# A graph network's layer 2 in one walk over the edges with a running maximum, edge parts from layer 1's walk, and PSUM sums in all walks

## The chip, the cores and the metric

The kernel runs on one core of one Trainium2 chip. The metric is the device time of one execution in microseconds. Before the change it is 6164.02 us, the median of three runs (6161.44 to 6171.49).

## What is computed

Four graph layers on 6250 nodes of 256 features and 100000 edges, sorted by their target node. Each layer adds to x something made from `h = relu(layernorm(x))`. Layer 0 takes its rows for the first 6250 edges only; the other three go over all edges. Cut to that:

```python
# layer 1: a sum over the edges of each target
out = segment_sum((h @ W)[src] * (dis[src] * dis[dst])[:, None], dst)

# layer 2 (8 heads of 32), xn = layernorm(h)
q, k, v = xn @ Wq + bq, xn @ Wk + bk, xn @ Wv + bv
ep = edge_attr @ We + be                       # 32 a edge, the same for all heads
scores = einsum(q[dst], k[src] + ep) * scale * edge_weight
ex = exp(scores - segment_max(scores, dst)[dst])
out = segment_sum(ex / segment_sum(ex, dst)[dst] * v[src], dst)
# then @ Wo, a residual, layernorm and a feed-forward with gelu

# layer 3 (8 heads of 32)
xp = h @ W
alpha = leaky_relu(a_src[src] + a_dst[dst] + a_edge, 0.2)
ea = exp(alpha - segment_max(alpha, dst)[dst])
out = segment_sum(ea / segment_sum(ea, dst)[dst] * xp[src], dst)
```

## The kernel before

**Steps.** The edges are cut into tiles of 128 and the nodes into 49 tiles of 128. A step is one edge tile with one node tile that it reaches: NS = 832 steps. `walk_tables` works out, for each step s, the node tile `step_j`, the first edge `step_base`, the source node of each of its 128 edges (`src`), the target's place in the node tile (`drel`), the edge weight, and a mask `neg`. `run_flags` writes to DRAM where a target's run of edges begins and ends (`k.runs`).

**A walk** goes over all steps. GpSimd gathers 128 rows of a table by `src` with one indirect DMA a step (L666, L877, L1113). A selection matrix `sel` (128 x 128, one where an edge's target is this node) is made by comparing `iota` with `drel`. TensorE multiplies `sel` with the gathered (and weighted) rows, which sums them by node. There are four such walks:

- Layer 1, `aggregate(..., False)`, L629 to L741: gathers rows of 256 floats, L666. VectorE makes `sel` one step at a time (L676). TensorE sums into one of four PSUM banks, by node tile, with accumulation (L704). After each step ScalarE copies the bank of the node tile before to `acc` (L728) and clears a bank for the one to come (L713).
- Layer 2's scores, `layer2_scores`, L845: gathers keys of 256 floats (L877); SyncE loads the step's edge features (L893). ScalarE makes `sel` (L961, L972). TensorE transposes `sel` and the features (L936, L937), multiplies the transposed `sel` with the queries of the node tile (L949) and the features with We and layer 3's folded edge weights (L951); ScalarE takes out the parts (L979, L980). VectorE adds edge part and key (L907), multiplies by the query (L915) and sums by head (L921).
- Layer 2's softmax, `segment_softmax`, L1379: not a walk but one stage over the whole table of scores, with scans over 6656 elements and transposes both ways.
- Layer 2's sums, `aggregate(..., True)`: as in layer 1 with rows of 264 floats (32 values and a one for each head), weighted on VectorE by the exponentials (L680).
- Layer 3, `layer3_edges`, L1027: one walk, in groups of 16 steps, with a running maximum. The logits of a group are transposed so that edges run along a row; scans find each run's maximum, and a small chain carries it from group to group (functions `maxima`, L1124 to L1229). A target whose run began in an earlier group gets the old sum multiplied by a factor (`scaled`, L1236). VectorE weights one step at a time (L1246), TensorE sums a step alone (L1285), and VectorE adds this to what it has for the node tile (`cur`, L1262); ScalarE stores it to `acc` (L1371).

**Order.** Each engine's queue runs in order. Work of step s on an engine is put at a tick; a lag in ticks is written by hand for each kind of work (`body(it, u)` with `a = u - LAG`), and the loop is unrolled 16 or 32 times. In layer 3 the weighting is 32 ticks behind the gather, with a ring of 32 gathered rows; in the other walks the ring has 8. Stages are separated: all engines end one before the next begins.

**PSUM and queries.** In layer 2's scores the queries lie in `acc`; in its sums the results go there. The softmax uses `acc` too. The node rows x stay in SBUF as `xr` throughout.

Of the kernel before, what the change touches and what calls it, by code (L numbers as in the profile page):

```python
# [33 lines left out]
BANKS = 4  # L34
CH = P // H
# [5 lines left out]
RW = P + 3  # L41
KT = D // P
# [63 lines left out]
def walk_tables(nc, k, src, dst, ew, x, xr):  # L106
    with ExitStack() as c:
# [3 lines left out]
        same_i = sb("same_i", [P, NS], I32)  # L111
        bank_i = sb("bank_i", [1, 2, NS], I32)
        places = sb("places", [1, 4, NS], I32)
# [47 lines left out]
        s_places, s_kept = sem("places"), sem("kept")  # L161
# [4 lines left out]
        with nc.Block() as block:  # L166
            @block.sync
            def _(sp):
# [26 lines left out]
                sp.dma_start(k.step_base[0:1, :], k.ij.ap()[0:1, 0:NS]).then_inc(s_ijback, 16)  # L195
                sp.dma_start(k.step_j[0:1, :], k.ij.ap()[1:2, 0:NS]).then_inc(s_ijback, 16)
                sp.dma_start(same_i[:, :], k.ij.ap()[1:2, 0:NS].to_broadcast([P, NS])).then_inc(s_ijback, 16)
# [17 lines left out]
                sp.wait_ge(s_places, 1)  # L215
                sp.dma_start(k.places.ap(), places[:, :, :]).then_inc(s_kept, 16)
                sp.dma_start(lo_next[:, :], k.lod.ap()[1:NPAD + 1].rearrange("(t p) -> t p", p=P)).then_inc(s_lon, 16)
                sp.wait_ge(s_kept, 16)
                sp.wait_ge(s_key0, 16)
# [90 lines left out]
            def _(dve):  # L310
# [48 lines left out]
                v(nc.vector.tensor_tensor(k.same[:, 1:NS], same_i[:, 1:NS], same_i[:, 0:NS - 1], ALU.is_equal))  # L359
                v(nc.vector.memset(k.same[:, 0:1], 0.0))  # L360

                j = k.step_j[0:1, :]
                v(nc.vector.tensor_scalar(bank_i[:, 0, :], j, 2.0, None, ALU.add))
                v(nc.vector.tensor_scalar(bank_i[:, 1, :], j, 3.0, None, ALU.add))
                bank = lambda out, a: nc.vector.tensor_scalar(out, a, BANKS - 1, 9, ALU.bitwise_and,
                                                              ALU.logical_shift_left)
                v(bank(places[:, 0, :], j))
                v(bank(places[:, 1, :], bank_i[:, 0, :]))
                v(bank(places[:, 2, :], bank_i[:, 1, :]))
                v(nc.vector.tensor_scalar(bank_i[:, 0, :], j, -1.0, 0.0, ALU.add, ALU.max))  # L370
                v(nc.vector.tensor_scalar(places[:, 3, :], bank_i[:, 0, :], float(AW), None, ALU.mult))
                dve.sem_inc(s_places, 1)

                for c0 in range(0, NT + NC, NC):
# [470 lines left out]
def layer2_scores(nc, k, keys, queries, we, ef):  # L845
# [137 lines left out]
    for n in range(R):  # L983
        k.seen[n] += 16 * (NS // R)
# [1102 lines left out]
```

## Time and profile before

| | us |
|---|---|
| Median of three runs | 6164.02 |
| The profiled execution | 6183.61 |
| Its span, first to last instruction | 6181.8 |
| Mean granted TensorE clock (share of 2.4 GHz) | 0.752 |
| TensorE busy | 4730.6 (77%) |
| VectorE busy | 3659.6 (59%) |
| GpSimd busy | 3509.9 (57%) |
| ScalarE busy | 2937.5 (48%) |

PE is TensorE's matmuls, PEld its weight loads, DVE is VectorE, ACT ScalarE, POOL GpSimd and SP SyncE. An fp32 matmul is recorded as two instructions. Shares over the whole span say little here, since the kernel is a sequence of stages with different limits; the rows below are therefore taken stage by stage. The end of a matmul is modelled, so a busy TensorE need not be one at its peak. "<-" names what ended an idle time; "issue" is time in which the engine waited for nothing that the profile shows.

### The profile page before, as it was taken

The page shows a single profiled execution, that of the slowest core. Times are in us where ns is not written, and L with a number is a line of the kernel's source. Part 1 is how long each engine was busy: PE and PEld are TensorE (multiplying, and loading weights), DVE is VectorE, ACT ScalarE, POOL GpSimd, SP SyncE. Part 2 cuts the span into 40 slices and gives each one's busy share as a digit, 9 for nine tenths or more (in the row PEclk, how much of TensorE's full clock was granted, in tenths as well). Part 3 has the DMA queues.
Part 4 walks back from the last instruction along what each step waited for, and adds up shares of the span by engine and source line. Part 5 has one row for each costly group of instructions (what it writes and reads, how often), then busy time and mean ns, then how long its engine had stood idle before and what let it go on. Part 6 is the DMA issues. An engine that isn't in the chain of part 4 may idle for free. (4 is left out here: it accounts for less than half of the span.)

```text
span 6181.8 us, 117467 instructions
## 1 busy us (share of the span) xinstructions
PE 4730.6 (77%) x18536; PEld 2897.2 (47%) x18537; DVE 3659.6 (59%) x10669; ACT 2937.5 (48%) x9852; POOL 3509.9 (57%) x3702
## 2 busy tenths in 40 slices
PE   0216999988488888887078888885997899999990
PEld 0113333333176666665033333334996555555650
DVE  6343333333557888887455555555322788888789
ACT  2214555555327888886045555553333333333333
POOL 2063777777306777776057777773000766666655
PEclk9957555556599999999556666667998777777775
DMA  4322333333124444444134444330001333333331
GB/s 126 86 56 79 105 105 105 105 105 105 52 78 123 131 131 131 131 131 137 19 82 109 108 108 109 108 106 17 0 0 61 103 96 97 97 94 98 94 81 44
DMA packets 381893, 564.73 MB, mean 91 GB/s; under 512 B 197294, under 2 KB 269196, under 8 KB 381543
## 3 DMA queue, kind: packets, MB, share of 16 engines
q0 software_dynamic: 168144, 464.55, 27.2%
q1 hardware_dynamic: 213658, 99.26, 6.3%
q14 instruction: 70, 0.57, 0.0%
q8 instruction: 21, 0.34, 0.0%
HBM read 516.98 MB, written 48.12 MB: 91 GB/s over the span
## 5 line engine op out<-in xcount | busy, mean ns | idle before, releaser
L1113 POOL DMA_INDIRECT le_got<-t_xp,srct x832 | 822.0, 988 | 840.3 <-POOLq L1877 431.1
L728 ACT ACTIVATE acc<-p_ag_sum x1664 | 643.0, 386 | 979.2 <-PE p_ag_sum L704 934.8
L704 PE MATMUL p_ag_sum<-p_ag_got,p_ag_sel 128*128 128x256 f32 x1664 | 944.7, 681 | 103.0 <-DMA p_ag_got<-t,srct 63.9
L704 PE MATMUL p_ag_sum<-p_ag_wgt,p_ag_sel 128*128 128x264 f32 x1664 | 896.5, 643 | 151.8 <-DVE p_ag_wgt L680 133.1
L676 DVE TENSOR_SCALAR p_ag_sel<-iota,drel 128x128 f32<-128x128 f32 x1664 | 577.6, 347 | 705.9 <-PE p_ag_sum L704 697.2
L877 POOL DMA_INDIRECT sc_got<-t_k,srct x832 | 788.6, 948 | 253.3 <-issue 237.3
L666 POOL DMA_INDIRECT p_ag_got<-t,srct x832 | 786.8, 946 | 253.5 <-issue 229.1
L666 POOL DMA_INDIRECT p_ag_got<-t_v,srct x832 | 786.6, 945 | 253.5 <-issue 202.9
L1285 PE MATMUL le_pa<-le_wgt,le_sel 128*128 128x264 f32 x1664 | 750.2, 546 | 17.0 <-DVE le_wgt L1246 6.4
L704 PEld LDWEIGHTS p_ag_sum<-p_ag_got,p_ag_sel 128*128 128x128 f32 x1664 | 398.2, 297 | 649.1 <-issue 649.0
L704 PEld LDWEIGHTS p_ag_sum<-p_ag_wgt,p_ag_sel 128*128 128x128 f32 x1664 | 368.0, 275 | 679.8 <-issue 679.1
L680 DVE TENSOR_TENSOR p_ag_wgt<-p_ag_got,edge 128x264 f32<-128x264 f32 x832 | 360.8, 434 | 509.1 <-DMA p_ag_got<-t_v,srct 508.9
L949 PE MATMUL sc_q<-acc,sc_tr 128*128 x1664 | 575.6, 428 | 104.5 <-issue 44.2
L713 ACT ACTIVATE p_ag_sum<-p_ag_zeros 128x256 f32 (+3 forms) x1672 | 645.1, 386 | 3.3 <-POOL p_ag_zeros L662 3.3
L907 DVE TENSOR_TENSOR sc_prod<-sc_got,sc_ep 128x256 f32<-128x256 f32 x832 | 353.9, 425 | 147.2 <-DMA sc_got<-t_k,srct 53.6
L1371 ACT ACTIVATE acc<-le_cur 128x264 f32 x832 | 350.2, 421 | 165.7 <-DVE le_cur L1262 79.5
L1360 ACT ACTIVATE le_tr<-le_pt 128x512 bf16<-128x512 f32 x208 | 124.2, 597 | 630.1 <-PE le_pt L1304 630.1
L968 ACT ACTIVATE sc_tr<-sc_t 128x256 f32<-128x256 f32 x832 | 318.8, 383 | 178.8 <-PE sc_t L937 149.6
L1285 PEld LDWEIGHTS le_pa<-le_wgt,le_sel 128*128 128x128 f32 x1664 | 333.9, 249 | 98.2 <-issue 35.4
L949 PEld LDWEIGHTS sc_q<-acc,sc_tr 128*128 128x128 f32 x1664 | 248.5, 188 | 274.2 <-issue 263.0
L1262 DVE SCALAR_TENSOR_TENSOR le_cur<-le_cur,same,le_pa 128x264 f32<-128x264 f32 x780 | 370.3, 475 | 0.4 <-issue 0.3
L1246 DVE TENSOR_TENSOR le_wgt<-le_got,le_ex 128x264 f32<-128x264 f32 x832 | 349.9, 421 | 10.4 <-ACT le_ex L1354 9.3
(315 smaller groups left out, 7998.7 us busy)
## 6 DMA issues: line engine op xcount, KB each, us to landing
sc_ef<-in_edge_attr_dram SPq DMA_DIRECT2D x832, 32.0 KB
p_ag_got<-t,srct POOLq DMA_INDIRECT x832
sc_got<-t_k,srct POOLq DMA_INDIRECT x832
p_ag_got<-t_v,srct POOLq DMA_INDIRECT x832
le_got<-t_xp,srct POOLq DMA_INDIRECT x832
t_v<-p_pj_b SPq DMA_DIRECT2D x49, 132.0 KB, 1.7
t_xp<-p_pj_b SPq DMA_DIRECT2D x49, 132.0 KB, 1.7
t<-p_pj_b SPq DMA_DIRECT2D x49, 130.0 KB, 3.0
```

The lines of the kernel that those rows point to most:

```text
L666: pool.indirect_dma_start(got[:, t % R, :], None, table, bass.IndirectOffsetOnAxis(k.src[:, t:t + 1], 0)).then_inc(s_got[t % R], 16)
L676: last = nc.vector.tensor_scalar(sel[:, u % W, :], k.iota[:, :], k.drel[:, ds(t, 1)], None, ALU.is_equal)
L680: last = nc.vector.tensor_tensor(wgt[:, u % W, :].rearrange("p (h c) -> p h c", h=H), got[:, u % R, :].rearrange("p (h c) -> p h c", h=H), ...
L704: nc.tensor.matmul(banks[:, ds(own, width)], sel[:, u % W, :], rhs, start=False, stop=True, skip_group_check=True).then_inc(s_mm, 1)
L713: clear = lambda at: nc.scalar.activation(banks[:, at], zeros[:, 0:width], ACT.Copy).then_inc(s_clear, 1)
L728: nc.scalar.activation(k.acc[:, ds(at[1][u % 4], width)], banks[:, ds(at[0][u % 4], width)], ACT.Copy).then_inc(s_acc, 1)
L877: pool.indirect_dma_start(got[:, t % R, :], None, keys, bass.IndirectOffsetOnAxis(k.src[:, t:t + 1], 0)).then_inc(s_got[t % R], 16)
L907: nc.vector.tensor_tensor(heads(prod[:, a % W, :]), heads(got[:, a % R, :]), epr[:, a % W, :].unsqueeze(1).to_broadcast([P, H, C]), ALU.ad ...
L949: nc.tensor.matmul(pq[r % W][:, 0:D], tr[:, r % 2, 0:P], queries[:, ds(j[0][r % 4] * D, D)], start=True, stop=True)
L1113: pool.indirect_dma_start(got[:, t % U, :], None, table, bass.IndirectOffsetOnAxis(k.src[:, t:t + 1], 0)).then_inc(s_got[t % U // G], 16)
L1262: nc.vector.scalar_tensor_tensor(out=cur[:, r % 4, :], in0=before, scalar=k.same[:, ds(s, 1)], in1=pa[r % 4][:, 0:AW], op0=ALU.mult, op1=A ...
L1285: nc.tensor.matmul(pa[u % 4][:, 0:AW], sel[:, u, :], wgt[:, u % 4, :], start=True, stop=True).then_inc(s_mm, 1)
```

## The change

- `layer2_scores`, `segment_softmax` and the second `aggregate` go. In their place `attention_edges` does layer 2 in one walk with the running maximum of layer 3. The same function, with other logits, takes the place of `layer3_edges`.
- Keys and values stand in one table `t_kv` (256 + 264 floats a row), gathered at once. The queries lie in `acc` at the place to which the tile's sum will later go.
- `layer1_edges` takes the place of the first `aggregate`. Beside layer 1's sums it loads the edge features, transposes two steps of them at a time, multiplies them with We and the folded weights for two steps at a time, and stores the results to DRAM (`ep_dram`, `ae_dram`) by group; layers 2 and 3 load them by group.
- The elementwise work on VectorE is done for four steps (a quad) in one instruction: `sel`, the weighting, key plus edge part, the head sums; the product with the queries for two.
- Both attention walks sum in the four PSUM banks, as layer 1 does. At the start of a group VectorE multiplies the current bank by the factor `fac`, which needs every matmul before it to be done.
- The factor is made with a diagonal and a selection `sel0` (8 partitions) in place of two small matmuls and a row of one partition.
- Layer 2's walk uses `xr` for its buffers: x is stored to DRAM ahead of layer 2's projections and loaded after the walk.
- `walk_tables` makes the bank and slot numbers in SBUF (`k.steps`) and `k.first`, the first target of each group; `same` goes.

The diff's core:

```diff
-def aggregate(nc, tag, k, table, weights):
+def layer1_edges(nc, k, table, we, be_row, ef):
...
+                    if u % 4 == 0 and live(it, u, U, NS):
+                        wait(dve, s_mm, t - 4)
+                        nc.vector.tensor_tensor(
+                            sel[:, u % 8:u % 8 + 4, :], k.iota[:, :].unsqueeze(1).to_broadcast([P, 4, P]),
+                            k.drel[:, ds(t, 4)].unsqueeze(2).to_broadcast([P, 4, P]), ALU.is_equal).then_inc(s_sel, 1)
...
+                        for m in range(2):
+                            last = nc.tensor.matmul(pw[n][:, m * 2 * EW:(m + 1) * 2 * EW], eft[:, n, m * P:(m + 1) * P], we,
+                                                    start=True, stop=True)
...
-def layer2_scores(nc, k, keys, queries, we, ef):
...
-def layer3_edges(nc, k, table, a_dst):
+def attention_edges(nc, tag, k, table, first, a_dst, room):
+    U, LAG = 2 * G, 36
...
+        got = sb("got", [P, U, first + AW])
...
+                nc.gpsimd.memset(zeros[:, :], 0.0).then_inc(s_zero, 1)
                 for t in range(NS):
-                    if t % G == 0 and t >= 2 * G:
-                        pool.wait_ge(s_stat, stat(t // G - 2, "add_src"))
-                    if t >= U:
-                        pool.wait_ge(s_rhs, t - U + 1)
+                    if t % 4 == 0 and t >= U:
+                        pool.wait_ge(s_wgt, (t - U) // 4 + 1)
                     pool.indirect_dma_start(got[:, t % U, :], None, table,
...
                 def body(it, u):
+                    if g := group(it, u, 2, 2):
+                        b, par, pair = g
+                        s = b * G
+                        at = offsets(nc, k.steps[OWN:OWN + 1, ds(s, 1)], mybir.EngineType.DVE, (BANKS - 1) * 512)[0]
+                        dve.wait_ge(s_stat, stat(b, "fac"))
+                        wait(dve, s_mm, s)
+                        dve.wait_ge(s_clear, s + (BANKS - 1))
+                        bank = by_head(banks[:, ds(at, AW)])
+                        nc.vector.tensor_tensor(bank, bank, fac[:, :].unsqueeze(2).to_broadcast([P, H, C1]), ALU.mult
+                                                ).then_inc(s_scaled, 1)
+                    if q := quad(it, u, U + 2):
+                        f, slot, t = q
+                        if slot % G == 0:
+                            dve.wait_ge(s_ex, it * 2 + (u - 2) // G - 1)
+                        wait(dve, s_mm, t - 4)
                         nc.vector.tensor_tensor(
...
-                        nc.vector.scalar_tensor_tensor(out=cur[:, r % 4, :], in0=before, scalar=k.same[:, ds(s, 1)],
-                                                       in1=pa[r % 4][:, 0:AW], op0=ALU.mult,
-                                                       op1=ALU.add).then_inc(s_cur, 1)
...
+                    if scored and (q := quad(it, u, 9)):
+                        f, slot, t = q
+                        arrived(it, u - 9)
...
+                    a = u - U - 3
                     if live(it, a, U, NS):
...
+                        pe.wait_ge(s_wgt, it * QB + a // 4 + 1)
+                        pe.wait_ge(s_clear, t + (BANKS - 1))
+                        if a % G == 0:
+                            pe.wait_ge(s_scaled, it * 2 + a // G + 1)
+                        nc.tensor.matmul(banks[:, ds(own_bank[0][a % 4], AW)], sel[:, a % U, :], wgt[:, a % 8, :],
+                                         start=False, stop=True, skip_group_check=True).then_inc(s_mm, 1)
...
+                        wait(act, s_mm, s)
                         wait(act, s_acc, s)
+                        nc.scalar.activation(k.acc[:, ds(at[1][r % 4], AW)], banks[:, ds(at[0][r % 4], AW)], ACT.Copy
+                                             ).then_inc(s_acc, 1)
+                        act.wait_ge(s_clear, s + BANKS)
+                        clear(ds(at[2][r % 4], AW))
...
-def segment_softmax(nc, tag, k):
...
+            with nc.Block() as block:
+                @block.sync
+                def _(sp):
+                    sp.dma_start(k.x_dram.ap(), xrv).then_inc(s_keep, 16)
...
+        attention_edges(nc, "e2", k, t_kv, D, None, xrv)
+        load(nc, "ldx", [(xrv, k.x_dram.ap())])
```

Where the two attention walks place their work, in ticks behind the gather of a step: `sel` and its transposes 6, ScalarE's copy of them 7, queries (or layer 3's target logits) 8 and 9, key plus edge part 9, product 10 and 11, head sums 12 (all for quads); the maximum of a group at ticks 24 to 33 after its first step, the bank product and the weighting 34, the sum matmul 35, copy and clear 36.

## Rows read from the trace of the kernel before

**Rows 1.** Busy times by stage: start:end, length, engines, PEclk, DMA share, GB/s.
```profile
573.00:1619.00 1046.00, 944.65 (x1664) 398.22 (x1664) 341.35 (x829) 547.78 (x1668) 786.66 (x832) 0.55 0.36 104
1619.00:1868.00 249.00, 151.91 (x704) 124.77 (x704) 139.31 (x459) 54.07 (x100) 0.92 (x3) 0.78 0.17 56
1868.00:2921.00 1053.00, 924.28 (x4992) 694.22 (x4992) 902.19 (x2498) 856.38 (x4160) 789.18 (x834) 0.99 0.48 130
2921.00:3127.00 206.00, 18.50 (x104) 17.23 (x104) 104.34 (x29) 16.23 (x27) 0.04 (x1) 0.54 0.18 33
3127.00:4173.00 1046.00, 896.51 (x1664) 368.03 (x1664) 531.36 (x1664) 561.47 (x1669) 786.84 (x833) 0.63 0.40 108
4173.00:4770.00 597.00, 506.34 (x3266) 457.93 (x3266) 202.24 (x518) 225.79 (x692) 71.48 (x98) 0.92 0.05 17
4770.00:6037.00 1267.00, 1150.47 (x5512) 739.56 (x5512) 1029.41 (x3699) 471.31 (x1145) 821.96 (x832) 0.75 0.36 94
```
**Rows 2.** Groups by line, the gathers: count, busy us, mean ns, idle before, releaser.
```profile
L877 POOL DMA_INDIRECT sc_got<-t_k,srct x832 | 788.6, 948 | 253.3 <-issue 237.3 <-DVE sc_prod L907 15.8
L666 POOL DMA_INDIRECT p_ag_got<-t_v,srct x832 | 786.6, 945 | 253.5 <-issue 202.9 <-DVE p_ag_wgt L680 50.6
L1113 POOL DMA_INDIRECT le_got<-t_xp,srct x832 | 822.0, 988 | 840.3 <-POOLq L1877 431.1 <-DVE le_wgt L1246 251.4 <-issue 132.4
```
**Rows 3.** Groups by line, VectorE's work for each step.
```profile
L907 DVE TENSOR_TENSOR sc_prod<-sc_got,sc_ep 128x256 f32<-128x256 f32 x832 | 353.9, 425 | 147.2 <-DMA sc_got<-t_k,srct 53.6 <-issue 33.5 <-ACT sc_ep L980 26.2
L915 DVE TENSOR_TENSOR sc_prod<-sc_prod,sc_q 128x256 f32<-128x256 f32 x832 | 344.9, 415 | 0.0
L921 DVE TENSOR_REDUCE edge<-sc_prod 128x256 f32 x816 | 337.3, 413 | 0.0
L676 DVE TENSOR_SCALAR p_ag_sel<-iota,drel 128x128 f32<-128x128 f32 x1664 | 577.6, 347 | 705.9 <-PE p_ag_sum L704 697.2 <-PEq L560 4.0 <-PEq L1410 1.1
L1262 DVE SCALAR_TENSOR_TENSOR le_cur<-le_cur,same,le_pa 128x264 f32<-128x264 f32 x780 | 370.3, 475 | 0.4 <-issue 0.3
L1270 DVE TENSOR_SCALAR le_sel<-iota,drel 128x128 f32<-128x128 f32 x832 | 237.8, 288 | 64.9 <-PE le_pa L1285 61.6
```
**Rows 4.** Groups by line, VectorE on longer rows.
```profile
L1470 DVE TENSOR_TENSOR p_sm_per<-p_sm_per,p_sm_p 128x512 f32<-128x512 f32 x13 | 8.2, 684 | 1.9 <-PE p_sm_p L1487 1.8
L1007 DVE TENSOR_TENSOR rf_f<-rf_k 104x1024 f32<-104x1024 f32 x1 | 1.2, 1227 | 7.5 <-DMA rf_k<-keys 7.5
L1012 DVE TENSOR_REDUCE rf_f<-rf_f 104x8 f32<-104x1024 f32 x1 | 1.2, 1221 | 0.0
```
**Rows 5.** Groups by line, layer 3's maximum: 3 of its 23 operations for each group.
```profile
L1203 DVE TENSOR_TENSOR_SCAN le_mx<-le_flags,le_init,le_run 128x128 f32<-128x128 f32 x52 | 24.9, 479 | 0.0
L1160 DVE TENSOR_TENSOR_SCAN le_part<-le_flags,le_pb 128x128 f32<-128x128 f32 x52 | 21.9, 421 | 68.5 <-PE le_pb L1289 68.5
L1177 DVE COPY le_chain<-le_chain 8x1 f32<-8x1 f32 x52 | 6.8, 131 | 0.0
```
**Rows 6.** A group by line (high clock), then layer 3's instructions by time (low clock).
```profile
L1758 PE MATMUL ff_o<-wf2t,acc 128*128 128x256 f32 x784 | 178.8, 382 | 3.0 <-DVE y L1731 3.0
...
5313.51 1.23 PE L1285 MATMUL le_pa<-le_wgt,le_sel 128*128 128x264 f32 x2
5314.53 0.42 PE L1304 MATMUL le_pt<-ident,le_sel 128*128 128x128 f32 x1
5314.74 1.09 PE L1285 MATMUL le_pa<-le_wgt,le_sel 128*128 128x264 f32 x2
```
**Rows 7.** Groups by line, ScalarE's clearing of a bank and copy of transposes.
```profile
L713 ACT ACTIVATE p_ag_sum<-p_ag_zeros 128x264 f32 x832 | 324.1, 390 | 0.0
L1360 ACT ACTIVATE le_tr<-le_pt 128x512 bf16<-128x512 f32 x208 | 124.2, 597 | 630.1 <-PE le_pt L1304 630.1
```
**Rows 8.** Busy times, eight us each, while x is first loaded (columns as rows 1).
```profile
72.00:80.00 8.00, 0.00 (x0) 0.00 (x0) 7.46 (x10) 4.79 (x6) 0.00 (x0) 1.00 1.07 350
80.00:88.00 8.00, 0.00 (x0) 0.00 (x0) 7.47 (x10) 6.85 (x8) 3.78 (x4) 1.00 1.09 355
```

More of the change, by code:

```diff
@@ L358, in _ @@
                 dve.wait_ge(s_ijback, 48)
[L359 to L372, printed above, removed]
+                bank = lambda row: nc.vector.tensor_scalar(row, row, BANKS - 1, 9, ALU.bitwise_and, ALU.logical_shift_left)
+                own, clear, last, slot = (k.steps[n:n + 1, :] for n in (OWN, CLEAR, LAST, SLOT))
+                v(nc.vector.tensor_scalar(own, all_j[OWN:OWN + 1, :], 0.0, None, ALU.add))
+                v(nc.vector.tensor_scalar(clear, all_j[CLEAR:CLEAR + 1, :], 2.0, None, ALU.add))
+                v(nc.vector.tensor_scalar(last, all_j[LAST:LAST + 1, :], 3.0, None, ALU.add))
+                v(nc.vector.tensor_scalar(slot, all_j[SLOT:SLOT + 1, :], float(AW), None, ALU.mult))
+                for row in (own, clear, last):
+                    v(bank(row))
                 for c0 in range(0, NT + NC, NC):
@@ L1080, in layer3_edges @@
+        s_init = sem("sinit")
+        STATS = (["weighted"] if scored else ["add_src", "add_edge", "ones", "leaky"]) + [
+            "cols_f", "mask", "scan", "scan_b", "cols", "heads", "carry", "chain", "chain_b", "sel0", "ini", "init", "run",
+            "whole", "rise", "diag", "subtract", "fac"]
+        MOVES = ["logits", "tails", "starts", "maxima", "factor"]
         stat = lambda b, name: b * len(STATS) + STATS.index(name) + 1
@@ L1340, in _ @@
+                    if g := group(it, u, 15, 1):
+                        pe.wait_ge(s_stat, stat(g[0], "subtract"))
+                        wait(pe, s_scaled, g[0])
+                        nc.tensor.matmul(px[:, 192:192 + H], sel0[:, :], diag[:, :], start=True, stop=True).then_inc(s_pe, 1)
+                ticks(pe, NS, U, LAG, body, 2)
             @block.scalar
             def _(act):
-                act_j = [None]
-                def body(it, u):
+                clear = lambda at: nc.scalar.activation(banks[:, at], zeros[:, :], ACT.Copy).then_inc(s_clear, 1)
@@ new lines, in _ @@
+                act.wait_ge(s_zero, 1)
+                for n in range(BANKS):
+                    clear(slice(n * 512, n * 512 + AW))
+                act.wait_ge(s_clear, BANKS)
+                at = [None, None, None]
+                def body(it, u):
+                    if q := quad(it, u, 7):
+                        f, slot, t = q
+                        act.wait_ge(s_tr, f + 1)
+                        wait(act, s_q, f * 2 - 2)
+                        nc.scalar.activation(tr[:, slot // 4 % 2, :], pt[:, :], ACT.Copy).then_inc(s_cp, 1)
```

916 lines of the change are left out of this document (367 added, 549 removed).

## The prediction

> **What bounds the kernel now.** I read first the busy times by stage [rows 1]. Four stages walk the 832 steps: layer 1 (573 to 1619 us), layer 2's scores (1868 to 2921), layer 2's sums (3127 to 4173) and layer 3 (4770 to 6037). The first three take 1046, 1053 and 1046 us though their other engines carry different loads, so one thing paces them. The grouped rows name it: a gather costs GpSimd 946 ns, and about 0.30 us pass before the next [rows 2], together 1.25 us; 832 x 1.25 = 1040 us. Layer 3 is another matter: 1267 us, 1.52 us a step, with GpSimd idle 251 us on VectorE's product. There VectorE is busy 1029 us and TensorE 1150 us at a mean clock of 0.75. Between scores and sums lie 206 us of softmax in which the gathers rest.
>
> VectorE's instructions overlap a little in the records: the three of the scores add up to 353.9 + 344.9 + 832 x 0.413 = 1042 us [rows 3], while the stage shows 902 us busy for 2498 of them [rows 1], so 56 ns of each lie under its neighbour; in layer 3 it is 72 ns. I use 65 ns.
>
> **Removed.** Layer 2's three stages and the 12 or so us of storing edge parts inside them: 4173 - 1868 = 2305 us [rows 1].
>
> **Added: layer 2's single walk.** It has one gather a step of 520 floats in place of two. GpSimd's price did not move between 256 and 264 floats [rows 2], so its floor stays at 1040 us. No row shows 520 floats; the bounds are 1.25 us a step (price by row count) and 2 x 0.946 + 0.30 = 2.19 us (price by bytes). I take the first, since a 3% wider row cost nothing. For the transfer: 104 GB/s took a DMA share of 0.36 [rows 1], so 289 GB/s would be all of it, and 128 x 2080 bytes take at least 0.92 us. It hides.
>
> VectorE now works four steps at a time. Single instructions give 1227 ns for a two-input operation on 1024 elements, 1221 ns for a reduction of 1024, 684 ns for 512 from PSUM [rows 4]; slope 1.06 ns an element, so 1056 elements take 1260 ns. Per four steps: weighting 1260, key plus edge part 1227, product with the query 2 x 684, head sums 1221, selection matrix (512 elements) about 684: 5760 ns, times 208 = 1198 us. Each of 52 groups adds the running maximum. In layer 3 today this is 23 instructions with 6.01 us a group (312.6 us in all, the dearest and the cheapest in [rows 5]). Layer 2 drops four that make layer 3's logits (1.10 us), and both lose `drop` and `fac_row` (0.36); it gains the weight, `sel0` and `diag` (0.74, at the price of operations of the same width): 5.29 us, 275 us in all. So 1473 us for 1248 + 1040 instructions, less 65 ns each: **1325 us busy**, above the gather floor. VectorE sets the pace: 1.59 us a step before it waits.
>
> The waits are not in today's trace. New is one on VectorE's own queue: at each group it must multiply a PSUM bank by the factor, after TensorE has finished the matmul of the step before. Behind it on VectorE's queue stand the next weighting, and so the gathers. To see what is late I lay out TensorE's quad. At the high clock a 256-column pair takes about 2 x 0.228 us (178.8 us for 784 instructions [rows 6]), at the low one a 264-column pair with a transpose 1.10 to 1.23 us [rows 6]. Per quad at the high clock: four transposes 0.6, four query pairs 1.9, four sum pairs 1.9, maximum work 0.6: 5.0 us, of VectorE's 6.4. But a sum matmul waits for a cleared bank, and ScalarE copies and clears one at 390 ns each [rows 7], in one queue with the 597 ns copy of the transposes: TensorE waits up to 1.5 us a quad. Its last sum matmul then ends some 5.6 us after the selection matrix; VectorE is there after 3.0 to 3.5. That is a 2 to 2.5 us stall a group, plus short ones on the maximum's matmuls (today 68.5 us for the first of them alone [rows 5]): 4.5 us a group, 235 us. Bounds: 75 us if TensorE is ahead everywhere, 400 us if each of the seven hand-overs costs 1 us. Fill and drain (36 ticks of lag) 30 us. Sum 1590, and 10 us for spells at the low clock: **1600 us**, 1.92 us a step.
>
> **The clock** decides whether TensorE stays under this. Levels are 1.2 and 2.4 GHz; the granted mean was 0.55 and 0.63 in the walks with one 256- or 264-column pair a step, 0.75 in layer 3 and 0.99 in the scores, with a pair, two transposes and a small pair [rows 1]. The stage with the most matmul work a step was the one that kept the high level. The new walk does two pairs, a transpose and the maximum's small matmuls in some 1.9 us, nearest to the scores; I expect a mean of 0.9 or more, and layer 3's 0.75 as the other end (rival B).
>
> **Layer 1.** The edge-feature work comes beside a gather-bound walk: per quad two transposes, four 80-column matmuls, and three small VectorE operations. TensorE already shows 945 us busy of 1046 at 0.55 [rows 1]. At the low clock the additions cost about 0.3 us a step, taking it to 1.2 to 1.5 us, while the mean clock should rise to about layer 3's. I charge 0.03 us a step: **+24 us**; bounds +5 (the scores carried the same feature loads for 7 us more [rows 1]) and +90 (low half the time). SyncE's stores wait 28 ticks behind; the next feature loads are queued behind them, which costs nothing at that lag. The setup (loads, fold) moves from before the scores to before this walk, 6 us either way, plus a second half: +2.
>
> **Layer 3.** VectorE loses the accumulate (475 ns, 832 times) and `scaled`, gains the bank product; the selection matrix falls from 288 ns to 171 a step: 208 x (1260 + 684) + 52 x 6110 ns = 722 us, less overlap 105 = 617 us. It is off the path. Next is GpSimd's 1040 us, or TensorE, which at the low clock needs near 1.4 us a step (sum pair 0.9, transposes 0.2, small ones 0.3). At 1.25 and 1.45 half and half, with 30 us to fill and drain, **1150 us**, a gain of 117; bounds 1070 and 1230.
>
> Here a rule of the Trainium skill speaks against the change. The 128-element selection compare took 288 to 347 ns as a single-source operation [rows 3]; the new form has two tensor inputs. By VectorE: DVE Perf Modes, "Mode 2x_2P", a single-source fp32 operation does two results a cycle and a two-tensor one cannot, so by the page the new form streams at half the rate. The 512-element row at 684 ns, 171 a step, outweighs this. SBUF — State Buffer, "Who interferes with whom", adds that the two-port mode locks GpSimd out; the selection rows' spread fits that, and gathers of layer 3 at 988 against 946 ns, though no row here separates it.
>
> **Small terms.** x is stored under the projections and read back alone: 6.4 MB at 350 GB/s [rows 8] is 18 us, with latency and issue **+22**. Its store may delay the tables' stores in the 249 us stage: +2. First-edge row in the prologue: +3 (two more dependent transfers, partly beside others).
>
> **Sum** against the profiled span: 6181.8 - 2305 + 1600 + 22 + 24 + 2 - 117 + 2 + 3 = 5413; the execution took 1.8 us more than its span: 5415. The median of the runs is 0.3% under the profiled one (6164.0 to 6183.6), so **5400 us**.
>
> **Rivals.**
> A. TensorE runs ahead and the stalls are small: layer 2's walk 1325 + 75 + 30 = 1430, layer 3 1070, layer 1 +5. For it: the scores ran TensorE at 0.99 with 89% busy. Against it: ScalarE's queue. Gives 5400 - 170 - 80 - 19 = 5130 us, 5230 if only layer 2's part comes.
> B. TensorE becomes layer 2's bound, at the low clock part of the time: 0.88 + 0.85 + 0.2 + 0.2 = 2.1 to 2.2 us a step, 1800 us; layer 1 +60, layer 3 1200. Layer 3 today, where TensorE is busy 91% at 0.75, speaks for it. 5400 + 200 + 36 + 50 = 5690; half of it 5550.
> C. The wide gather costs by bytes, or its landing comes too late: VectorE's first use is 7 ticks after the slot is freed, 12 us today's rate, against 4 x 1.25 plus a landing. At 2.19 us a step: 1822 + 20, 5640 us.
> D. Slower than before. Every matmul at the low clock with nothing overlapped, because sum matmul, clear, copy and query take turns on three queues: 1.22 + 1.22 + 0.42 + 0.3 us on TensorE and 0.4 of ScalarE a step, above 3.5 us, layer 2 at 2960 and layer 1 at +200: about 6930 us. It decides from the point at which layer 2's walk exceeds 2305 + 64 = 2369 us, 2.85 us a step. Against it: in the scores the same sort of turns (transposes, copy, matmul, VectorE) held 1.25 us a step.
>
> **Chances.** Forecast (5300 to 5480) 0.50; A 0.17; B 0.18; C 0.10; D 0.03; the rest, between or beyond, 0.02. The range 5190 to 5650 leaves out half of A, the full form of B and D. Every case but D is far beyond 0.2%, about what a measurement of this kernel can tell from no change: faster 0.97, same 0.005, slower 0.025.
>
> **What would show it.** Layer 2's walk as one stage of near 1600 us, VectorE busy 80 to 85% there, its largest idle time before the bank product, released by TensorE; the quad weighting near 1260 ns; the gather at 946 ns with GpSimd waiting for the weighting; clock above 0.85. Layer 3 near 1150 with GpSimd seldom waiting; layer 1 under 1080. Wrong if the gather is dearer than 1.0 us, if VectorE's idle time in layer 2 is under 100 or over 450 us, or if the clock there is below 0.8.

## The result, and the profile after

The changed kernel took **6338.01 us** (median of four runs, 6335.32 to 6339.37), the kernel before 6164.34 us in the same comparison (6161.44 to 6171.49): ratio 1.0279, 95% interval 1.0262 to 1.0297. It is 2.8% slower; the forecast was 5400 us. The profiled execution spans 6337.5 us, 155.7 more than before.

Busy times by stage of after, columns as in [rows 1]: layer 1's walk, layer 2's walk, the load of x, layer 3's walk.

```profile
573.00:1624.00 1051.00, 764.60 (x2912) 484.49 (x2912) 295.38 (x831) 534.44 (x1665) 791.70 (x831) 0.91 0.54 146
1868.00:3829.00 1961.00, 1373.80 (x4576) 889.65 (x4576) 1347.48 (x2289) 658.16 (x1982) 836.85 (x833) 0.80 0.45 122
3829.00:3850.00 21.00, 0.00 (x0) 0.00 (x0) 0.00 (x0) 0.00 (x0) 0.00 (x0) 0.56 0.76 307
4448.00:6192.00 1744.00, 1319.08 (x5408) 804.24 (x5408) 661.26 (x1614) 652.03 (x1982) 803.70 (x833) 0.51 0.26 69
```

Layer 2 now takes 1961 + 21 us in place of 2305, a gain of 323. Layer 1's walk is 5 us longer, the stage behind it 5 us shorter. **Layer 3's walk, to which little seemed to be done, went from 1267 to 1746 us by the same stage limits (4447 to 6193): +479.** These are the whole difference: -323 + 5 - 5 + 479 = 156. In layer 3 VectorE is busy 661 us of 1744, GpSimd 804 and TensorE 1319. TensorE's granted clock there is 0.51; in layer 3 of before it was 0.75 [rows 1]. No engine is full.

The groups that answer to [rows 2], [rows 4] and [rows 6], by line:

```profile
L1023 POOL DMA_INDIRECT e_got<-t_kv,srct x832 | 836.5, 1005 | 1073.5 <-DVE xr L1176 880.4 <-issue 193.1
L1023 POOL DMA_INDIRECT e_got<-t_xp,srct x832 | 803.4, 966 | 898.4 <-DVE le_room L1176 689.7 <-issue 208.7
L1237 PE MATMUL e_sum<-xr 128*128 128x264 f32 x1664 | 687.6, 504 | 131.1 <-ACT e_sum L1295 75.8 <-issue 52.4 <-DVE xr L1176 2.3
L1237 PE MATMUL e_sum<-le_room 128*128 128x264 f32 x1664 | 971.7, 688 | 126.8 <-ACT e_sum L1295 85.8 <-issue 19.6 <-DVE le_room L1176 18.2
L1176 DVE TENSOR_TENSOR xr<-e_got,e_ex 128x1056 f32<-128x1056 f32 x208 | 260.0, 1250 | 4.8 <-PE e_sum L1237 4.8
L1215 DVE TENSOR_TENSOR le_room<-iota,drel 128x512 f32<-128x512 f32 x208 | 143.0, 689 | 315.7 <-PE e_sum L1237 314.3
```

The single instructions cost what was forecast: the quad weighting 1250 ns (forecast 1260), the quad selection 689 (684). The wide gather is 1005 ns in the mean with a median of 946, and a gather of 256 floats took 945 to 948 in the mean [rows 2]: twice the bytes did not double it. What grew is the half of a sum pair in layer 3, 688 ns against 546 in this group of before (single pairs of it are in [rows 6]), and waiting:

```profile
L1285 PE MATMUL le_pa<-le_wgt,le_sel 128*128 128x264 f32 x1664 | 750.2, 546 | 17.0 <-DVE le_wgt L1246 6.4
```

The largest waits of VectorE and, in layer 3, of TensorE (total, times, longest):

```profile
DVE e_sum L1168 <- PE e_sum L1237: 527.5, 102, 7.7
DVE le_room L1215 <- PE e_sum L1237: 314.3, 100, 5.8
```
```profile
PE e_pt L1245 <- DVE le_room L1215: 277.8, 204, 7.2
```

Each of VectorE and TensorE waits for the other. The timeline shows it, over the start of a group in layer 3 (start us, us, engine, line; in brackets idle time before and what ended it):

```profile
5317.85 1.23 PE L1237 MATMUL e_sum<-le_room 128*128 128x264 f32 x2
5319.37 0.44 DVE L1168 TENSOR_TENSOR e_sum<-e_sum,e_fac 128x264 f32 x1 [4.64 <-PE e_sum L1237]
5319.72 1.25 DVE L1176 TENSOR_TENSOR le_room<-e_got,e_ex 128x1056 f32<-128x1056 f32 x1
5320.89 0.68 DVE L1215 TENSOR_TENSOR le_room<-iota,drel 128x512 f32<-128x512 f32 x1
5321.24 1.15 POOL L1023 DMA_INDIRECT e_got<-t_xp,srct  x1 [6.45 <-DVE le_room L1176]
...
5321.63 1.11 PE L1245 MATMUL e_pt<-ident,le_room 128*128 128x128 f32 x4 [2.55 <-DVE le_room L1215]
...
5322.87 0.60 ACT L1308 ACTIVATE e_tr<-e_pt 128x512 bf16<-128x512 f32 x1 [5.21 <-PE e_pt L1245]
...
5327.07 1.23 PE L1237 MATMUL e_sum<-le_room 128*128 128x264 f32 x2
...
5328.45 0.69 DVE L1215 TENSOR_TENSOR le_room<-iota,drel 128x512 f32<-128x512 f32 x1 [5.71 <-PE e_sum L1237]
...
5329.20 1.11 PE L1245 MATMUL e_pt<-ident,le_room 128*128 128x128 f32 x4 [0.90 <-DVE le_room L1215]
```

The last sum matmul of a tick ends; only then may VectorE make the selection matrix (L1215), because its 32-slot ring is reused by the quad 32 steps on and the wait `s_mm >= t - U + 4` at lag 6 asks for a matmul that TensorE issues in the **same tick** (lag U + 3). TensorE's next instruction is the transposes of that matrix. So once a quad, TensorE stands still for a full turn of VectorE; once a group the bank product and the weighting stand in the turn as well. ScalarE waits for the transposes with its next clears queued behind. And every sum pair here takes 1.23 us, the low level of the clock.

**Theories.** T1: the selection matrix' wait makes VectorE and TensorE take turns. T2: the bank product's wait does, once a group. T3: the low clock itself is the cause and not only an effect. T1 and T2 wait for the same matmul, so they may hide each other. A later one, the queue theory: ScalarE's copy of the transposes stands ahead of the clears and holds them back.

### The profile page after: what moved, and what is told of

Same layout as the page of the kernel before. It is cut to its first block and busy times, and to the rows that moved or that the text cites. A ratio compares the mean times of both kernels' runs of the same rounds, so it can differ in the third digit from the quotient of the medians.

```text
span 6337.5 us, 96907 instructions
## 1 busy us (share of the span) xinstructions
PE 4258.8 (67%) x17496; PEld 2861.9 (45%) x17497; DVE 3054.7 (48%) x6686; ACT 2330.5 (37%) x6815; POOL 2758.4 (44%) x2869
## 5 line engine op out<-in xcount | busy, mean ns | idle before, releaser
L1023 POOL DMA_INDIRECT e_got<-t_kv,srct x832 | 836.5, 1005 | 1073.5 <-DVE xr L1176 880.4
L1023 POOL DMA_INDIRECT e_got<-t_xp,srct x832 | 803.4, 966 | 898.4 <-DVE le_room L1176 689.7
L1237 PE MATMUL e_sum<-le_room 128*128 128x264 f32 x1664 | 971.7, 688 | 126.8 <-ACT e_sum L1295 85.8
L661 POOL DMA_INDIRECT l_got<-t,srct x832 | 792.6, 953 | 253.6 <-PE l_sum L725 173.7
L725 PE MATMUL l_sum<-l_got,l_sel 128*128 128x256 f32 x1664 | 628.3, 468 | 298.9 <-DMA l_got<-t,srct 264.6
L1329 ACT ACTIVATE acc<-e_sum x1664 | 643.1, 387 | 481.8 <-issue 290.7
L1237 PE MATMUL e_sum<-xr 128*128 128x264 f32 x1664 | 687.6, 504 | 131.1 <-ACT e_sum L1295 75.8
L1295 ACT ACTIVATE e_sum<-e_zeros 128x264 f32 (+1 forms) x1672 | 659.9, 395 | 22.2 <-POOL e_zeros L1019 20.9
L1263 PE MATMUL e_pq<-acc,xr 128*128 x1664 | 579.7, 484 | 24.2 <-issue 19.4
L1237 PEld LDWEIGHTS e_sum<-le_room 128*128 128x128 f32 x1664 | 418.1, 310 | 249.1 <-issue 229.4
L1245 PE MATMUL e_pt<-ident,xr 128*128 128x128 f32 x832 | 159.0, 321 | 387.8 <-DVE xr L1215 387.8
```

What stands on the lines that cost most here:

```text
L661: pool.indirect_dma_start(got[:, t % R, :], None, table, bass.IndirectOffsetOnAxis(k.src[:, t:t + 1], 0)).then_inc(s_got[t % R], 16)
L725: nc.tensor.matmul(banks[:, ds(at[0][u % 4], D)], sel[:, u % 8, :], got[:, u % R, :], start=False, stop=True, skip_group_check=True).then_ ...
L1023: pool.indirect_dma_start(got[:, t % U, :], None, table, bass.IndirectOffsetOnAxis(k.src[:, t:t + 1], 0)).then_inc(s_got[t % U // 4], 16)
L1237: nc.tensor.matmul(banks[:, ds(own_bank[0][a % 4], AW)], sel[:, a % U, :], wgt[:, a % 8, :], start=False, stop=True, skip_group_check=True ...
L1245: last = nc.tensor.transpose(pt[:, n * P:(n + 1) * P], sel[:, slot + n, :], k.ident[:, :])
L1263: last = nc.tensor.matmul(pq[:, 2 * n * D // 2:2 * n * D // 2 + D], one_hot, k.acc[:, ds(tile + AW, D)], start=True, stop=True)
```

## The experiments

The times are medians; walks and clocks come from the one execution that was profiled, cut at the first and last instruction on the PSUM banks. "Before" in these comparisons had medians of 6168 to 6177 us.

| kernel | us | layer 2's walk, clock | layer 3's walk, clock |
|---|---|---|---|
| after | 6338 | 1961, 0.80 | 1744, 0.51 |
| e1 old layer 3 | 5860 | 1959, 0.81 | 1263, 0.77 |
| e2 selection twice | 6327 | 1994, 0.78 | 1698, 0.57 |
| e3 no bank product | 6103 | 1818, 0.84 | 1657, 0.51 |
| e4 bank product late | 6191 | 1871, 0.83 | 1690, 0.51 |
| e5 TensorE filled | 6217 | 1964 | 1618, 0.81 |
| e6 both cures | 5694 | 1638, 0.87 | 1433, 0.61 |
| e7 twice, no product (one run) | 5855 | 1700, 0.86 | 1523, 0.60 |
| e8 e4 + old layer 3 | 5761 | 1872 | 1265, 0.77 |
| e9 e6 + old layer 3 | 5606 | 1638, 0.88 | 1345, 0.72 |
| e10 e6, filled | 5847 | 1638, 0.86 | 1568, 0.82 |
| e11 turn later | 6164 | 1835, 0.83 | 1702, 0.57 |
| e12 turn later, copy last | **5502** | 1611, 0.86 | 1262, 0.70 |
| e13 e6, copy last | 5553 | 1658, 0.82 | 1266, 0.78 |
| e14 e12 + old layer 3 | 5515 | 1610, 0.86 | 1270, 0.76 |
| e15 copy last alone | 6005 | 1784, 0.87 | 1592, 0.60 |
| e16 e12, product early | 5610 | 1682, 0.86 | 1304, 0.74 |

**e1: is it layer 3's own order?** `layer3_edges` and `k.same` are those of before.

```diff
-                attention_edges(nc, "e3", k, t_xp, 0, a_parts, room[:, :])
+            layer3_edges(nc, k, t_xp, a_parts)
```

> Layer 3 keeps the walk of before (per-step selection, accumulation on VectorE in SBUF); layer 1 and layer 2 are those of after. All theories say that layer 3 takes its 1267 us again in place of 1746: 6338 - 479 = 5860 us, faster than both kernels. If the lower clock of layer 3 were inherited from the longer layer-2 walk ahead of it and not made by layer 3's own order, the old walk would also be slow here: above 1500 us, total above 6090.

5859.63 us, ratio to before 0.9497 (0.9481 to 0.9513); the walk 1263 us at 0.77. The 479 us are made in layer 3's new walk and nowhere else, and layers 1 and 2 of the change alone make the kernel 5% faster.

**e2, e3, e4: one hand-over at a time.** In e2 `sum_sel` is made right before the weighting, and the sum matmuls use it:

```diff
-        sel = part_of_room(U, P)
+        sel, sum_sel = part_of_room(8, P), part_of_room(8, P)
...
-                        wait(dve, s_mm, t - U + 4)
+                        wait(dve, s_tr, f - 1)
```

In e3 the block `if g := group(it, u, 2, 2)` is left out with TensorE's waits on `s_scaled` (one of them becomes a wait for the factor). In e4 the whole block moves down:

```diff
                 def body(it, u):
-                    if g := group(it, u, 2, 2):
...
+                    if g := group(it, u, 2, 2):
...
                     if q := quad(it, u, 6):
                         f, slot, t = q
                         wait(dve, s_mm, t - U + 4)
```

> The selection matrix is made a second time beside the weighting (691 ns a quad more on VectorE, 144 us a walk), and each copy has a ring of 8 slots. The early copy then waits only for transposes, no longer for the sum matmuls of the quad weighted four ticks before (idle 314 us in layer 3, 74 us in layer 2). Theory T1 (this wait makes VectorE and TensorE take turns): layer 3 1746 - 300 = 1450 us, layer 2 about -74 + 144 = +0 to +70 us, total about 6050 to 6110. Theory T3 (TensorE at its low clock is the bound in layer 3, 6.3 us busy of 8.4 a quad, and its waits are for other things): layer 3 falls by less than 100, total 6300 to 6400.

> Leaves out the multiplication of the PSUM bank by the factor, and the waits for it, in both walks, so sums over a rise of the maximum are not rescaled; the factor itself is still computed. Theory T2 (the hand-over TensorE, VectorE, TensorE at each group is the loss): its 528 us idle and 46 us of work go, both walks together 400 to 550 us shorter, total about 5800 to 5940. Theory T1: the same matmul is awaited in the same tick by the selection matrix, so the wait only moves there: less than 200 us, total 6140 to 6300.

> The bank product is issued behind the weighting and the key product of its tick instead of ahead of them, right before the selection matrix, which waits for the same matmul. The wait of 5.1 us a group is then covered by 1.26 us (layer 3) or 1.26 + 0.68 us (layer 2) of VectorE's work. T2: 104 groups by 1.3 to 1.9 us: 130 to 200 us shorter, total 6140 to 6210. Rival: TensorE is held as long as before by the product itself and only the idle time moves: 6300 to 6340.

e2 6326.83 us (1.0248, 1.023 to 1.0265): 11 less than after, next to nothing. T1 alone was expected to give 230 to 290 us. e3 6102.60 us (0.988, 0.9863 to 0.9896): 235, about half of what T2 promised. e4 6191.31 us (1.0026, 1.0015 to 1.0038): 147, as T2 said, for the mere place of one instruction in the queue. In e2 TensorE still waits for the early selection, though this no longer waits for it:

```profile
PE e_pt L1249 <- DVE le_room L1218: 260.9, 135, 7.2
```

204 waits became 135, but longer ones. By the order of the code, the early selection stands behind the second selection and the weighting of its tick, and once a group behind the bank product with its wait too. Neither theory holds alone.

**e5: the clock.** Four matmuls a quad with results that nothing reads go where TensorE stands waiting.

```diff
+                        wait(pe, s_cp, f)
+                        for _ in range(0 if scored else 4):
+                            nc.tensor.matmul(pt[:, 0:P], k.ident[:, :], k.ident[:, :], start=True, stop=True)
                         pe.wait_ge(s_sel, f + 1)
-                        wait(pe, s_cp, f)
```

> In layer 3's walk four more 128x128 matmuls a quad, with results that nothing reads, are issued on TensorE where it now stands waiting for the selection matrix (1.65 us a quad). Theory T3 (the walk is slow because TensorE, left idle between turns, is granted 0.51 of its clock and a sum pair takes 1.24 us): the clock rises to 0.75 or more, a sum pair to 0.9 us or less, the walk from 1744 to 1500 us or less, total 6100 or less. Rival (the clock is a symptom; turns and counts set the time): the clock moves little, the extra 208 x 4 x 0.43 = 350 us lie partly in the wait, and the walk is unchanged or up to 100 us longer, total 6330 to 6450.

6216.96 us (1.0073, 1.0052 to 1.0093). More work made the walk 126 us shorter. TensorE's instructions there:

```profile
L1237 PE MATMUL e_sum<-le_room 128*128 128x264 f32 x1663 | 726.6, 528 | 171.9 <-ACT e_sum L1297 126.6 <-issue 28.7 <-DVE le_room L1176 7.3
L1244 PE MATMUL e_pt<-ident 128*128 128x128 f32 x1664 | 300.6, 341 | 6.2 <-PEq L1720 6.2
```

The clock went from 0.51 to 0.81, as T3 said, and half a pair from 688 to 528 ns, but the gain is half of what it promised (244 or more). The Trainium skill (TensorE: Matmul & The Clock Gate, "Part 1: The HAM clock gate") says that the clock depends on how busy the array has been recently; by that, the trace agrees, with 0.51 before and 0.81 after the idle time was filled. The busy share of a stage does not tell the clock, though: layer 1's walk was granted 0.55 with TensorE busy 90% in before, and 0.91 at 73% in after. That a lower clock and the turns then feed each other (longer matmuls, a longer wait for VectorE, more idle time) is the likely reading; e5 shows only the step from filled idle time to a higher clock and a shorter walk.

**e6, e7: both hand-overs.** e6 is e2 with `sel` one tick sooner (lag 5) and the bank product last in its tick; e7 is e2 and e3 together.

> The selection matrix is made twice as in e2, the early one a tick sooner, and the bank product is issued last in its tick, so that neither holds back the weighting nor the transposes. If T1 and T2 are one mechanism (each alone is hidden behind the other, since both wait for the same matmul of the same tick), the gain is larger than the sum of e2 (-11) and e4 (-147): layer 3 to 1500 us or less, layer 2 to 1800 or less, total 5950 or less. If they are independent: -147 - 11 = 6180 us. If T3 alone counts: about 6150 to 6200, with the clock of layer 3 still near 0.5.

> Selection matrix twice as in e2, and the bank product left out with its waits as in e3 (sums over a rise of the maximum are not rescaled). What is left is the cost of the other hand-overs, the clears and the clock. T1 and T2 as one mechanism: about 5850 us, layer 3 below 1450. Independent: 6338 - 11 - 235 = 6090 us.

e6 **5694.20 us** (0.9222, 0.9202 to 0.9241): 644 less than after, four times the 158 that e2 and e4 gave apart. That comparison is not clean, since e6 also makes the selection a tick sooner, which neither e2 nor e4 did. e7 has nothing but the edits of e2 and e3: it took 5855 in its one run, 483 less, against 11 + 235 = 246 apart. The difference is far beyond the spread of runs, so T1 and T2 hide each other, as two waits for one matmul would. e6 keeps the product and still beats e7, which drops it, by 161 us. What goes with this is TensorE's wait for the selection in layer 3, 99.9 us in e7 and 7.8 in e6, where it is made a tick sooner: the place in the queue matters more than the work. VectorE in e6's layer 2 is busy 1454 us of 1638, near its bound.

**e8, e9, e10: combinations.**

> Layer 3 of before, layers 1 and 2 of after with the bank product issued late as in e4. The two edits lie in different walks, so their gains add: 5860 (e1) less the 90 us of layer 2 in e4 (1961 to 1871) = 5770 us. If the walks depended on each other through the clock, more than 40 us off that.

> e6's layer 2 (selection matrix twice, bank product last in its tick) and layer 3 of before. The walks are independent: 5694 (e6) + 1263 - 1433 (layer 3 of e1 less that of e6) = 5525 us.

> e6 and in layer 3 the four unused matmuls a quad of e5. In e6 layer 3 takes 1433 us with TensorE 1204 us busy at a clock of 0.61. T3 (the clock is what remains): clock 0.8 or more, TensorE's own work at 0.65 of a sum pair's 1.24 us, layer 3 down to 1250 to 1330 us, total 5520 to 5600. Rival (TensorE now waits so little, 229 us, that the added 208 x 4 x 0.34 = 280 us lie on its path): layer 3 at 1430 or more, total 5690 to 5850.

e8 5761.10 us (0.9337, 0.9317 to 0.9357): the walks add up, within 10 us. e9 5605.75 us (0.9088, 0.9063 to 0.9112), 81 more than the sum. Its old layer 3 takes 1345 us, with one new entry among the waits:

```profile
DVE le_wgt L1571 <- issue: 77.1, 23, 3.7
```

23 stops of 3.35 us, some 51 us (32 steps, a pass of the loop) apart, with nothing that the profile shows to wait for; the same code in e1, e8 and e14 has none (the last section has more on them).

e10 5846.81 us (0.9482, 0.9455 to 0.9509) is *slower* than e6 by 153, with the clock at 0.82. Filling paid 126 us when TensorE had 425 us of idle time to put it in, and cost 135 when it had 229: the clock saved 1664 x 140 ns = 233 us of sum matmuls, the fill took 310, and the waits for clears rose by 84 (90.4 to 173.9). The rival's range held. T3 is a part of the loss, and filling is not a cure.

**e11, e12: without a second selection.** e11: the transposes and all behind them one tick later, so that TensorE has a sum matmul to do in VectorE's turn; bank product as in e4, the copy at lag 8. The first diff shows VectorE's product and TensorE's transposes and queries. e12: besides, ScalarE's block of the copy, which stood first in its body, comes behind the clear (second diff).

```diff
-                        if scored and (q := quad(it, u, 10 + m)):
+                        if scored and (q := quad(it, u, 11 + m)):
...
-                    if q := quad(it, u, 6):
+                    if q := quad(it, u, 7):
...
-                        if q := quad(it, u, 8 + m):
+                        if q := quad(it, u, 9 + m):
```
```diff
-                    if q := quad(it, u, 8):
...
                         clear(ds(at[2][r % 4], AW))
+                    if q := quad(it, u, 8):
+                        act.wait_ge(s_tr, f + 1)
+                        wait(act, s_q, f * 2 - 2)
+                        nc.scalar.activation(tr[:, slot // 4 % 2, :], pt[:, :], ACT.Copy).then_inc(s_cp, 1)
```

> One selection matrix as in after, the bank product before it as in e4, but TensorE's transposes, their copy, the query matmuls and the product with the query come one tick later: TensorE has one more sum matmul to do while VectorE makes the selection matrix, and VectorE's wait for the same tick's matmul stays. If the loss is that TensorE stands still during VectorE's turn (1.65 us a quad): about the gain of e6 without its 144 us of second selection, layer 2 near 1650, layer 3 near 1500, total 5700 to 5850. If it is VectorE's standing still: no better than e4, 6190 us.

> e11 with one order changed on ScalarE's queue: the copy of the transposes comes behind the copy-out and the clear of its tick, not ahead of them. In e11 TensorE no longer waits for the selection matrix but 296 us (layer 3) and 452 us (layer 2) for a cleared bank, while ScalarE stands in front of the clears waiting for transposes. If that queue is the new wait: both walks lose most of it, layer 2 near 1550, layer 3 near 1500, total 5650 to 5800. If ScalarE's clears are late for another reason (the count of copy-outs and clears, 2 x 0.39 us a step): no change, 6100 to 6170.

e11 6163.77 us (0.9993, 0.998 to 1.0006): only 28 less than e4, where 340 or more were expected. By its number the rival (VectorE's standing still) did better; e12 will show why it is not the reason. TensorE's wait moved. In e11's layer 3, and then layer 2, it waits for

```profile
PE e_sum L1237 <- ACT e_sum L1295: 296.2, 207, 2.4
```
```profile
PE e_sum L1237 <- ACT e_sum L1295: 451.9, 204, 5.1
```

where the wait for the selection is 7.8 and 13.4 us. L1295 is the clear of a bank. ScalarE copies the transposes first in its tick, and stands before the clears until they come (here 3.85 us):

```profile
5001.88 1.08 PE L1237 MATMUL e_sum<-le_room 128*128 128x264 f32 x2
...
5002.20 0.60 ACT L1308 ACTIVATE e_tr<-e_pt 128x512 bf16<-128x512 f32 x1 [3.85 <-PE e_pt L1245]
5004.00 0.39 ACT L1329 ACTIVATE acc<-e_sum  x1 [1.20 <-issue]
...
5004.81 1.24 PE L1237 MATMUL e_sum<-le_room 128*128 128x264 f32 x2 [1.85 <-ACT e_sum L1295]
```

e12 **5502.03 us (0.8911, 0.8889 to 0.8933)**, 662 less than e11 for the order of one copy. Its two walks, by busy times:

```profile
1866.00:3477.00 1611.00, 1215.06 (x4572) 805.51 (x4572) 1346.57 (x2289) 661.61 (x1976) 927.75 (x833) 0.86 0.54 149
4093.00:5355.00 1262.00, 1091.33 (x5408) 742.66 (x5408) 662.56 (x1617) 661.98 (x1981) 843.39 (x833) 0.70 0.36 95
```

Not an instruction was added or removed against after. The timeline in layer 3 now has, in the same place:

```profile
4707.37 0.75 DVE L1215 TENSOR_TENSOR le_room<-iota,drel 128x512 f32<-128x512 f32 x1 [3.59 <-PE e_sum L1237]
4707.53 1.24 PE L1237 MATMUL e_sum<-le_room 128*128 128x264 f32 x2 [0.15 <-issue]
...
4708.56 1.06 PE L1245 MATMUL e_pt<-ident,le_room 128*128 128x128 f32 x4
...
4709.42 1.96 PE L1237 MATMUL e_sum<-le_room 128*128 128x264 f32 x4
```

VectorE still waits for the sum matmul (168.8 us in this walk, 383.7 in e11), but TensorE goes on with the next one meanwhile and finds the matrix ready.

**e13, e14.** e13 is e6 with the copy last, e14 is e12 with layer 3 of before.

> e6 (selection twice) with the same change of ScalarE's order. There TensorE waits 130 us (layer 2) and 90 us (layer 3) for clears. Queue theory: up to 100 us less, 5600 to 5680. Rival: the queries now wait 0.8 us a quad for the later copy, VectorE paces layer 2 anyway (1454 us busy of 1638): 5690 to 5760.

> e12's layer 2 (one selection matrix, TensorE's turn a tick later, copy last) with layer 3 of before. Queue theory: 573 + 1050 + 245 + 1560 + 30 + 600 + 1265 to 1345 + 145 = 5470 to 5550 us. The 80 us between the ends is what e9 showed: in e9 the same layer-3 code had 23 stops of 3.35 us on VectorE, once in each pass of its loop, that e1 and e8 have not. If only TensorE's idle time and not the clears were the cause: 5740.

e13 5553.36 us (0.8998, 0.8974 to 0.9022): 141 less than e6, all of it in layer 3 (1433 to 1266); in layer 2, where VectorE carries the second selection, 20 us are lost. e14 5515.07 us (0.8937, 0.8915 to 0.8958). With its queues in order the new layer 3 (1262) is as fast as the old one (1263 to 1270), and no faster.

**e15, e16: was the copy's place enough?**

> After with one order changed: ScalarE's copy of the transposes stands behind the copy-out and the clear of its tick. Alone it frees the clears, but TensorE still stands 1.65 us a quad for the selection matrix, and its queries now wait for a copy 0.8 us later. Theory (three links of one round of turns, each of which must go): small, 6250 to 6340 us. Rival (ScalarE's order alone was the cause of e12's 662 us): about 5700.

> e12 with the bank product again ahead of the weighting, as in after. It holds the weighting and the gathers back by one wait for TensorE a group. From e4 (147 us for two walks) it should cost 100 to 200 us: 5600 to 5700 us. If the three links are one chain, e12's gain goes almost entirely: above 6000 us.

| bank product late | TensorE's turn later | copy last | us |
|---|---|---|---|
| no | no | no | 6338 (after) |
| yes | no | no | 6191 (e4) |
| yes | yes | no | 6164 (e11) |
| no | no | yes | 6005 (e15) |
| no | yes | yes | 5610 (e16) |
| yes | yes | yes | 5502 (e12) |

e15 took 6004.66 us (0.9728, 0.9711 to 0.9744): the copy's place alone gives 333, far more than the theory of three links that must all go expected (at most 88) and half of what the rival did. e16 5610.25 us (0.9088, 0.9073 to 0.9103), as expected: the late product is worth 108 there, 147 in after. The later turn is worth 394 once the copy is last (e16 against e15), and 28 before that (e11 against e4). So the two strong links are ScalarE's copy ahead of the clears and TensorE's transposes right behind VectorE's selection. They hide each other unequally: with the copy in its old place, moving the transposes gives 28 of 394 us; with the transposes in theirs, moving the copy still gives 333 of 662. The bank product is a third link, smaller, and worth much the same with the others gone (108) as before (147). Two rows of the full table, product late with the copy last, and the later turn alone, were not run.

## Why the prediction was wrong

The miss is 938 us. Layer 3's walk makes 596 of it (1746 against 1150), layer 2's 361 (1961 against 1600), and layer 1 gives 19 back.

- **Instruction costs, the gather, the small terms held.** VectorE was busy 1347 us in layer 2 (forecast 1325) and 661 in layer 3 (617), the gather's median stayed at 946 ns (its mean, 1005, lies just above the 1.0 us that I had set as a sign of being wrong), x cost 21 us (22). Layer 1 gave +5, its lower bound, not +24; its clock was 0.91 where before had 0.55. The two-input selection cost 172 ns a step (689 over 4), against 288 to 347 [rows 3]. The Trainium skill (VectorE: DVE Perf Modes, "Mode 2×_2P") says that this fast mode is open to one-input operations and not to two-input ones; that was weighed against the new form, and by these numbers it did not decide.
- **Layer 2's stalls: the term that failed first.** I took 235 us, 4.5 a group, from TensorE's quad at the high clock: the bank product's wait and short ones on the maximum's matmuls. Measured: 1961 - 1347 = 614 us in which VectorE does nothing, less some 30 to fill. The bank product's wait was forecast at 2 to 2.5 us and is 5.6 in this walk (285.6 over 51). Missing from the sum was the selection's wait on a matmul of its own tick (74 us of VectorE's time here, and 387.8 us in which TensorE waits for the selection): I did not set the lags (6, and U + 3 for the matmul) against the ring of 32, which leaves no slack at all.
- **ScalarE's queue: named and under-priced.** "TensorE waits up to 1.5 us a quad" for clears was there, but as a cost inside TensorE's 5.6 us. It is a link of a round: e15 shows its place worth 333 us by itself.
- **The clock: in layer 2 forecast 0.9 or more, measured 0.80; in layer 3 taken as low with one chance in two, measured 0.51.** I read it off the amount of matmul work a step. Layer 3 of after does much the same matmul work a step as before, at 0.51 against 0.75, with TensorE idle 425 us of the walk against 117. e5, with work added in the idle time and nothing else changed, had 0.81.
- **Layer 3 at 1150: the costliest step.** "It is off the path", said of VectorE, was the error. Busy 661 of 1744, VectorE was in the round all the same, since TensorE stood still in each of its turns. I priced the walk as GpSimd's work or TensorE's, whichever is more. In the old walk each tick had a weighting, an accumulation and a selection on VectorE, and the selection waited for a matmul issued two ticks before (lag 2 against U); in the new one a quad's weighting and selection fall in one tick, and the selection waits for a matmul of that tick. The 1262 us of e12 show that even in order this walk would not have been 1150.
- **Rivals.** D named the nearest mechanism, "sum matmul, clear, copy and query take turns on three queues", but left out VectorE's selection, with a chance of 0.03 and a price of 3.5 us a step; measured 2.36 and 2.10. Its deciding point, layer 2's walk above 2369 us, was put on the wrong walk: layer 2 stayed at 1961 and the kernel was slower through layer 3. B (5690) has TensorE as a bound, which it is not where it stands idle 425 of 1744 us.
- **The sum against e12.** With three orders changed the same work takes 5502 us, layer 2 at 1611 (forecast 1600) and layer 3 at 1262 (forecast 1150). Even there the agreement is partly luck: VectorE stands idle 264 us in layer 2, near the 275 of the forecast, but 193.9 of them are the bank product's wait at 3.8 us a group, not 2 to 2.5, and the short waits on the maximum's matmuls are all but gone.

## What to carry to other kernels

When lags are written by hand, list for every wait the tick at which the awaited instruction is issued. A wait on the same tick is a turn, and turns add up where overlapped work would not: layer 3 took 1744 us with no engine busy more than 1319. Undo suspected waits together before calling any of them innocent, since each can hide the other (11 and 235 us apart, 483 together). When work is batched in fours, put one instruction of other work between the batch and its user (e11 and e12), and let nothing that waits stand ahead of what frees a buffer (e12 and e15).

## What the runs showed that was not expected

- The order of one ScalarE copy was worth 662 us of 6164 with nothing else changed (e11 to e12).
- Added TensorE work that no one reads shortened a walk by 126 us (e5) and, with the turns gone, lengthened one by 135 (e10).
- Two loops stop for some 3 us once in each pass. In e9's layer 3 it is VectorE (23 times, some 51 us or 32 steps apart), with nothing that the profile shows to wait for. In layer 2 it is ScalarE, in e6, e9, e10, e11, e13 and e15 put down to `issue`, for instance

```profile
ACT e_ex L1322 <- issue: 71.8, 23, 3.5
```

  in e6. In the other kernels with the new walk a part of the same 23 stops is put down to VectorE's factor, in e12 for instance

```profile
ACT e_ex L1312 <- DVE e_fac L1156: 67.3, 21, 3.4
```

  with the other 2 under `issue` (after has 13 and 10). So ScalarE's stops are in e11 and in e12, and are no part of the 662 us between them; VectorE's are in e9 alone. They go with packets on an instruction queue. Over the whole of e9, then of e1:

```profile
q14 instruction: 297, 2.43, 0.1%
```
```profile
q14 instruction: 182, 1.49, 0.1%
```

  In layer 3's walk alone this queue moved 132 packets in e9 and 16 in e1 and e8, which is 5 more a stop; in layer 2's walk it moved 129 or 130 in each of after, e6, e9, e11, e12, e13 and e15. That these passes load their instructions again, and stop for it, fits both; no run was made to test it, and why the same layer-3 code does so in e9 and not in e1, e8 and e14 stays open.
- What keeps layer 3 at 1262 us in e12, where TensorE is busy 1091 and GpSimd's gathers need some 1040 (832 at 1.25 us), stays open.
- A gather's median is 946 ns at 520 floats too, but single ones took up to 4.4 us in e6's layer 2 (mean 1216). Neither the cause nor whether the walk depends on it was tried.
